# Two query tiles of the last pair transposed on TensorE in an attention kernel

**Trace summary.** One profiled execution on the slowest core, in us unless ns is written; L12 is line 12 of the kernel. 1 busy time (PEld: TensorE's weight loads), 2 busy tenths in 40 slices (PEclk: granted clock), 3 DMA queues, 4 the chain that ended last, 5 costly groups with the idle time before them and its releaser, 6 DMA issues.

```text
span 675.9 us, 10712 instructions
## 1 busy us (share of the span) xinstructions
PE 628.5 (93%) x3382; PEld 393.6 (58%) x3382; DVE 548.6 (81%) x797; ACT 363.6 (54%) x659; POOL 255.3 (38%) x312
## 2 busy tenths in 40 slices
PE   4999999999999999999999999999998786999996
PEld 3775565545565565655555566555654344688884
DVE  4889999999999999899999999899998826333334
ACT  5576566566665566556665565556564313333332
POOL 3662632264224632164226522363212405422224
PEclk9899999999999999999999999999999798899999
DMA  8079889888898899888997999888787981033221
GB/s 286 11 204 224 219 206 257 215 202 219 232 224 202 214 216 244 209 204 210 238 237 182 221 228 232 207 217 213 197 201 182 264 243 67 32 97 99 90 87 62
DMA packets 56099, 128.30 MB, mean 190 GB/s; under 512 B 15856, under 2 KB 20976, under 8 KB 55792
## 3 DMA queue, kind: packets, MB, share of 16 engines
q1 hardware_dynamic: 45296, 101.97, 59.2%
q10 hardware_dynamic: 10752, 25.70, 14.0%
HBM read 23.80 MB, written 1.05 MB: 37 GB/s over the span
## 4 chain that ended last, share of the span: by engine, by line
PE 55%; DVE 16%; SPq 11%; issue 5%; DMA 4%; ACT 4%; POOL 3%; ACTq 2%; DVEq 0%; POOLq 0%
PE tail L944 14%; PE slot L890 12%; SPq L387 10%; DVE st L745 7%; PE slot L1002 7%; PE slot L997 7%; PE tail L816 6%; PE slot L816 6%; DVE prob L734 4%; DMA pt<-st 2%; ACT prob L579 2%; PE tail L953 2%; ACTq L631 2%; DMA wq_raw<-in_wq 1%; PE slot L848 1%
## 5 line engine op out<-in xcount | busy, mean ns | idle before, releaser
L579 ACT ACTIVATE prob<-prob,negmax 128x896 f32<-128x896 f32 x224 | 233.6, 1043 | 199.0 <-DVE negmax L734 192.0
L734 DVE CUSTOM_DVE_ANT_0 prob<-slot,lower,negmax_old 128x896 f32<-128x896 f32 x224 | 246.2, 1135 | 24.8 <-PE slot L890 24.6
L745 DVE STREAM_TRANSPOSE st<-prob 128x896 f32<-128x896 f32 x224 | 235.3, 1089 | 11.5 <-DMA pt<-st 11.3
L944 PE MATMUL tail<-pt,val 128*64 128x512 f32 x784 | 183.9, 606 | 5.9 <-ACT outT_sb L610 4.7
L944 PEld LDWEIGHTS tail<-pt,val 128*64 128x64 f32 x784 | 51.5, 138 | 100.7 <-issue 93.7
L890 PE MATMUL slot<-k_hi,q_hi 64*128 64x448 f32 x448 | 94.6, 416 | 8.2 <-DVE negmax L734 4.3
L890 PEld LDWEIGHTS slot<-k_hi,q_hi 64*128 64x128 f32 x448 | 42.7, 184 | 75.6 <-issue 67.7
L890 PE MATMUL slot<-k_hi,q_lo 64*128 64x448 f32 x448 | 83.4, 364 | 0.0
L890 PE MATMUL slot<-k_lo,q_hi 64*128 64x448 f32 x448 | 83.1, 363 | 0.0
L467 POOL TENSOR_TENSOR total<-total,alpha 128x8 f32<-128x8 f32 x28 | 5.8, 207 | 186.1 <-ACT alpha L635 186.1
L489 POOL TENSOR_TENSOR k_lo<-k_raw,k_hi 128x896 fp32r<-128x896 f32 x27 | 57.1, 2114 | 3.9 <-POOL k_hi L486 0.2
(11 more groups left out here) (127 smaller groups left out, 846.0 us busy)
## 6 DMA issues: line engine op xcount, KB each, us to landing
pt<-st SPq DMA_DIRECT2D x672, 112.0 KB, 3.1
pt<-st ACTq DMA_DIRECT2D x224, 112.0 KB, 3.4
w_raw<-in_w SPq DMA_DIRECT2D x32, 256.0 KB, 2.8
x_raw<-in_x SPq DMA_DIRECT2D x13, 448.0 KB, 4.2
mask_raw<-in_mask SPq DMA_DIRECT2D x7, 448.0 KB, 4.8
mt_raw<-in_mt SPq DMA_DIRECT2D x2, 512.0 KB, 7.2
wo_raw<-in_wo SPq DMA_DIRECT2D x1, 1024.0 KB, 6.6
m_res<-in_mn SPq DMA_DIRECT2D x1, 1024.0 KB, 5.4
```

Of the source, the lines that this page charges most:

```text
L579: nc.scalar.activation(unit, unit, ACT.Exp, bias=negmax[:, p, u:u + 1], scale=-1.0, accum_out=psumrow[:, p, u:u + 1]).then_inc(exp_done, 1)
L734: nc.vector.tensor_tensor_reduce(out=prob[:, i % 2, h].rearrange("p (b n) -> p b n", b=2), in0=slot[:, j, :, :HALF], in1=lower[:, i].rearr ...
L745: nc.vector.transpose(st[:, g].rearrange("p b (h k) (t i) -> p h k b t i", h=2, t=2)[:, h, :, :, t2], prob[:, i % 2, h].rearrange("p (k b ...
L944: last = nc.tensor.matmul(outT[DH * h:DH * h + DH], val[:, val_at(i, parity ^ (p < 0)), head(p, h)], moving, start=(i == 0), stop=(i == KT ...
```

**Starting point.**

| what | value |
|---|---|
| median of 3 runs | 677.67 us (676.63 to 679.48) |
| span of the profiled execution | 675.9 us (no other time of that execution is at hand) |
| busy over the span: PE, DVE, ACT, POOL | 93%, 81%, 54%, 38% |
| mean granted TensorE clock | 0.983 |
| last scores of the last pair end on VectorE, last exponential ends on ScalarE | 533.9, 535.1 us |
| ScalarE's copy of 128x512 from PSUM (C) | 0.59 us |
| a run of 18 projection products, 128x512 each | 548.76 to 552.73 us |
| VectorE's steps between D of pair 3 and the first layer norm, 3 subtractions of weights | 565.12 to 566.92 us |

**Computes.**

```python
q = (M @ Wq.T).reshape(e, h, dh).transpose(1, 0, 2)        # e = 512 queries, h = 8 heads, dh = 64
kv = x @ Wkv.T + bkv                                        # n = 6250 keys, 256 inputs each
k, v = jnp.split(kv, 2, axis=-1)                            # each n x 512, split into heads as q is
sim = jnp.einsum('hid,hjd->hij', q, k) * dh ** (-0.5)
sim = jnp.where(mask, sim, -1000000000.0)
attn = jax.nn.softmax(sim, axis=-1)
out = jnp.einsum('hij,hjd->hid', attn, v)
out = out.transpose(1, 0, 2).reshape(e, h * dh)
out = out @ Wo.T + bo
m = layer_norm(out + M)
ffn = jax.nn.relu(m @ W1.T + b1) @ W2.T + b2                # hidden width 2048
z = layer_norm(ffn + m)
```

**Modification.** In the last chunk the last two query tiles of the last pair (t = 2, 3) no longer take the steps X, M and B. A new step P has TensorE transpose their 28 tiles of 128 x 128 from `prob` into PSUM, in 8 groups of at most 4 tiles; VectorE copies the 4 groups of t = 2 into `pt`, ScalarE the 4 groups of t = 3. B of the first two tiles comes after P. The rest of TensorE's list up to the last part of the projection is in a new order: W of pair 3 comes after the first two query tiles of the projection of pairs 0 and 1 instead of after all four, and the other projection steps are set between the later F and G steps.

```diff
@@ -41,6 +41,8 @@
 QUAD = 4
 LANES = P // QUAD
 PAIR_LANDED = 16 * QUAD * QUAD
+TURN_ORDER = ((2, 0), (2, 1), (2, 2), (3, 0), (3, 1), (3, 2), (3, 3), (2, 3))
+TURNS = -(-2 * KT // QUAD)
 
 
 
@@ -117,19 +119,21 @@
                     step = (kind, p - 1, i)
                 if first and step[1] < 0 or last and (kind in "JRQ" or step[1] == PAIRS) or not last and kind in "IO":
                     continue
+                if last and step in (("X", PAIRS - 1, 2), ("B", PAIRS - 1, 0)):
+                    continue
                 out.append(step)
                 if kind == "A" and last and step[1] >= 0:
                     out.append(("N", step[1], 0))
     if last:
         a, b = PAIRS - 2, PAIRS - 1
-        out.extend([("F", 1, 0), ("A", 1, 0), ("N", 1, 0)])
-        out.extend([("X", b, 3), ("M", b, 1), ("B", b, 1), ("Z", b, 0), ("I", b, 1), ("O", b, 1)])
-        out.extend([("G", 0, 0), ("T", 0, 0), ("D", 0, 0)])
-        out.extend([*(("W", a, kt) for kt in range(3)), ("G", 1, 0), ("T", 1, 0), ("D", 1, 0)])
-        out.extend([*(("W", a, kt) for kt in range(3, KT)), ("C", a, 0), ("Y", 0, 0), ("F", a, 0), ("A", a, 0), ("N", a, 0)])
-        out.extend([("Y", 0, 1), ("Y", 0, 2), ("Y", 0, 3), ("G", a, 0), ("T", a, 0), ("D", a, 0)])
-        out.extend([*(("W", b, kt) for kt in range(KT)), ("C", b, 0), ("Y", 1, 0), ("F", b, 0), ("A", b, 0), ("N", b, 0)])
-        out.extend([("Y", 1, 1), ("Y", 1, 2), ("Y", 1, 3), ("G", b, 0), ("T", b, 0), ("D", b, 0)])
+        out.extend([("P", 2, 0), ("P", 2, 1), ("F", 1, 0), ("P", 2, 2), ("G", 0, 0), ("T", 0, 0)])
+        out.extend([("A", 1, 0), ("P", 3, 0), ("P", 3, 1), ("P", 3, 2), ("P", 3, 3), ("N", 1, 0), ("D", 0, 0), ("P", 2, 3)])
+        out.extend([("B", b, 0), ("Z", b, 0), ("I", b, 1), ("O", b, 1)])
+        out.extend([*(("W", a, kt) for kt in range(4)), ("G", 1, 0), ("T", 1, 0), ("D", 1, 0)])
+        out.extend([*(("W", a, kt) for kt in range(4, KT)), ("C", a, 0), ("Y", 0, 0), ("F", a, 0), ("A", a, 0), ("N", a, 0)])
+        out.extend([("Y", 0, 1), *(("W", b, kt) for kt in range(KT)), ("C", b, 0), ("G", a, 0), ("T", a, 0), ("D", a, 0)])
+        out.extend([("Y", 0, 2), ("F", b, 0), ("A", b, 0), ("N", b, 0), ("Y", 0, 3), ("Y", 1, 0), ("G", b, 0), ("T", b, 0), ("D", b, 0)])
+        out.extend([("Y", 1, 1), ("Y", 1, 2), ("Y", 1, 3)])
         out.extend([("Y", 2, t) for t in range(QT)])
     return out
 
@@ -241,6 +245,7 @@
         v_filled, v_copied = sem("v_filled"), sem("v_copied")
         f_filled, acc_added = sem("f_filled"), sem("acc_added")
         pv_done = sem("pv_done")
+        turn_filled, turned = sem("turn_filled"), [sem(f"turned{t}") for t in (2, 3)]
         outT_copied = sem("outT_copied")
         acc_scaled = sem("acc_scaled")
         drop_ready, alpha_ready = sem("drop_ready"), sem("alpha_ready")
@@ -337,6 +342,17 @@
         def m_bank(t):
             bank = (slot[:, 2, 1], tail[:, 0], tail[:, 1])[t % 3]
             return bank.rearrange("p (k n) -> p k n", k=MC)
+
+        def turn_bank(t, i):
+            if t == 2:
+                return (slot[:, 0, 0], slot[:, 0, 1], outT, slot[:, 0, 0])[i]
+            return (slot[:, 1, 0], slot[:, 1, 1], slot[:, 2, 1], slot[:, 0, 1])[i]
+
+        def turned_blocks(t, i):
+
+            count = min(QUAD, 2 * KT - QUAD * i)
+            out = pt[:, move_buf(PAIRS - 1, 1), :, QUAD * i:QUAD * i + count, LANES * (t % 2):LANES * (t % 2) + LANES]
+            return out, turn_bank(t, i)[:, :P * count].rearrange("p (k a n) -> p a k n", k=count, a=QUAD)
 
         def gather_bank(p):
             return slot[:, 2, p % 2]
@@ -609,6 +625,12 @@
                             act.wait_ge(f_filled, n)
                         nc.scalar.copy(outT_sb[:].rearrange("p (g t a i) -> p g a t i", g=2, a=QUAD, t=2),
                                        outT.rearrange("p (g a t i) -> p g a t i", g=2, a=QUAD, t=2)).then_inc(outT_copied, 1)
+                    if kind == "P" and p == 3:
+                        if i == 0:
+                            act.wait_ge(pv_done, KT * (pair_no(c, 1) + 1))
+                        act.wait_ge(turn_filled, TURN_ORDER.index((p, i)) + 1)
+                        blocks, src = turned_blocks(p, i)
+                        nc.scalar.copy(blocks, src).then_inc(turned[1], 1)
                     if kind == "T":
                         act.wait_ge(aoT_filled, p + 1)
                         nc.scalar.activation(ao2[0][:, p], gather_bank(p), ACT.Identity, bias=bv_sb[:, p:p + 1]).then_inc(aohi, 1)
@@ -756,6 +778,12 @@
                         dve.wait_ge(acc_added, n + 1)
                         dve.wait_ge(inv_ready, p + 1)
                         nc.vector.tensor_tensor(by_head(acc[:, p]), by_head(acc[:, p]), per_head(inv, p), ALU.mult).then_inc(norm_ready, 1)
+                    if kind == "P" and p == 2:
+                        if i == 0:
+                            dve.wait_ge(pv_done, KT * (pair_no(c, 1) + 1))
+                        dve.wait_ge(turn_filled, TURN_ORDER.index((p, i)) + 1)
+                        blocks, src = turned_blocks(p, i)
+                        nc.vector.tensor_copy(blocks, src).then_inc(turned[0], 1)
                     if kind == "D":
                         dve.wait_ge(aohi, p + 1)
                         nc.vector.scalar_tensor_tensor(out=ao2[1][:, p], in0=gather_bank(p), scalar=bv_sb[:, p:p + 1], in1=ao2[0][:, p],
@@ -934,8 +962,14 @@
                                 pe.wait_ge(outT_copied, n)
                             else:
                                 pe.wait_ge(v_copied, 4)
-                            for g in range(2):
-                                pe.wait_ge(landed[move_buf(p, g)], PAIR_LANDED * moves(c, p))
+                            pe.wait_ge(landed[move_buf(p, 0)], PAIR_LANDED * moves(c, p))
+                            if c == CHUNKS - 1 and p == PAIRS - 1:
+                                for t in range(2):
+                                    pe.wait_ge(turned[t], TURNS)
+                            else:
+                                pe.wait_ge(landed[move_buf(p, 1)], PAIR_LANDED * moves(c, p))
+                            if c == CHUNKS - 1 and p == PAIRS - 2:
+                                pe.wait_ge(turned[0], 3)
                         if p == 0:
                             pe.wait_ge(v_copied, KT * c + i + 1)
                         first_buf = move_buf(p, 0)
@@ -952,8 +986,28 @@
                         for t in range(QT):
                             last = nc.tensor.transpose(tp[:, P * t:P * t + P], outT_sb[:, P * t:P * t + P], ident[:])
                         last.then_inc(f_filled, 1)
+                    if kind == "P":
+                        t, first = p, QUAD * i
+                        count = min(QUAD, 2 * KT - first)
+                        h_last = (first + count - 1) // KT
+                        pe.wait_ge(exp_done, U * pair_no(c, PAIRS - 1) + 2 * t + h_last + 1)
+                        if t == 2 and i == 0:
+                            j, before = unit_use(c, PAIRS - 1, 2, 1)
+                            pe.wait_ge(drained[j], before + 1)
+                        if t == 2 and i == 2:
+                            pe.wait_ge(outT_copied, pair_no(c, 1) + 1)
+                        if t == 2 and i == 3:
+                            pe.wait_ge(turned[0], 1)
+                        if t == 3 and i == 3:
+                            pe.wait_ge(turned[0], 2)
+                        for m in range(count):
+                            h, kt = divmod(first + m, KT)
+                            last = nc.tensor.transpose(turn_bank(t, i)[:, P * m:P * m + P], prob[:, t % 2, h, P * kt:P * kt + P], ident[:])
+                        last.then_inc(turn_filled, 1)
                     if kind == "G":
                         pe.wait_ge(norm_ready, p + 1)
+                        if p == 1:
+                            pe.wait_ge(turned[1], 3)
                         if p == 0:
                             emptied = dict(unit_use(c, PAIRS - 1, t, h) for t in range(QT) for h in range(2))
                             for j in range(RING):
```

**Estimate beforehand.** TensorE bounds the kernel almost throughout, but a chain over several engines sets the time at the change. There 14 us of TensorE work plus 3.85 us make about 17.8 instead of 21.7 us: 673.8 us, range 671.8 to 676.2.

**After the run.** Faster: a run takes 0.97% less time than it did.

The kernel after took 670.93 us (median of 4 runs, 670.49 to 672.57) against 677.15 us before in the same comparison (4 runs, 676.5 to 679.48): ratio 0.9903, 95% interval 0.9882 to 0.9925. Timed again, 6 runs beside 17 of before, it took 672.18 us against 677.54 us, ratio 0.9938 (0.9917 to 0.9958). That ratio is not the quotient of the two medians (0.9921): by it the kernel is 4.2 us faster, by the medians 5.4 us. The two intervals overlap between 0.9917 and 0.9925, that is 5.1 to 5.6 us less.

What follows compares the result with a forecast made beforehand.

Steps and rivals of the forecast that it cites:

- the mechanism: Around the last pairs: removing two VectorE block transposes and 16 DMAs shortens a chain of waits over several engines; 3.9 us less.
- the term behind the second-last pair's multiplication: From that multiplication's end to the first layer norm: about 17.8 us instead of 21.7, the whole gain of 3.9 us.
- The copies out of PSUM: After the new TensorE transposes: 8 copies of about 0.6 us each over two engines, claimed to hide.
- Layer norm and feed-forward: Behind the changed stretch: both should keep their length; no gain or loss claimed.
- the term ahead of it: Up to the end of the second-last pair's multiplication: near 545 us, as before; added work pays for the lost clock dip.
- The transposes: Ahead of the second-last pair's multiplication: 28 on TensorE, about 4.4 us at full clock, most before 537.5 us in idle time.
- The multiplication itself with the gathering of pair 1 in it and small waits: Second-last pair: 6.2 us for the multiplication, plus pair 1's gathering and small waits, ending near 545 us if clock stays up.
- The prediction's way to the other side: Clock falls to 0.50, transposes and multiplication end at 547 us, later work or copy waits take 2 us; about 677.5 us.

**Why the prediction was wrong in size and right in mechanism.**

The forecast was 673.8 us with a range of 671.8 to 676.2 us, 3.9 us less than before. The kernel took 670.93 us in the first comparison, just below the range, and 672.18 us when timed again. The direction and the mechanism held, the size was too small. How much too small rests on the first comparison (6.2 us less) and on the stretches of the traces (5.5 us less); by the ratio of the second comparison, 0.9938, the gain is 4.2 us (2.8 to 5.6), which the forecast would fit too.

**The main cause of the gain** is that the last pair's last two query tiles no longer pass through VectorE's block transposes and 16 DMAs, together with the new order that this allows. The stretch from the last pass over the scores to the first layer norm was 32.97 us and is 27.46 us. Of these 5.5 us, 3.4 us lie ahead of the projection, which starts 9.66 us after the last pass instead of 13.08 us: ScalarE no longer issues DMAs until 544.5 us and so makes its splits before the second-last pair's multiplication with the values ends, and that multiplication itself runs at full clock. The other 2.1 us lie behind it (17.80 instead of 19.89 us) and come from the order (with the new transposes and the old order they are 19.94 us): the last pair's multiplication starts 13.1 us after the last pass instead of 19.6 us, ahead of half of the projection of the first two pairs.

Neither part does it alone. With only the new order the kernel took 677.1 us (ratio 1.001): TensorE waited 0.98 us for the last DMA and started the last pair 4.6 us later than in the kernel after. With only the transposes on TensorE and the old order it took 675.21 us (ratio 0.9961). Both together gave 0.9903 and, timed again, 0.9938. The stretch is 32.48 us with the order alone and 30.24 us with the transposes alone.

**Right: the term behind the second-last pair's multiplication.** The prediction summed 17.8 us from the end of that multiplication to the first layer norm, against 21.7 us. The trace shows 17.73 us against 21.65 us (the layer norm starts at 566.84 us before, and not at 566.92 us as it was read). The copies out of PSUM hid, as said: that multiplication starts as soon as the transposes are through. Layer norm and feed-forward kept their length (109.1 us before, 108.9 us after). The projection starts without its wait of 1.75 us, and the last pair's normalisation and split now run beside other projection products, where the old order left TensorE idle for 1.56 us. This term is the forecast 3.9 us.

**Wrong: the term ahead of it.** This is the step that failed. The prediction let the second-last pair's multiplication end near 545 us, as before, since the added transposes would cost what the full clock gives back, so that nothing was left of either. It ends 9.73 us after the last pass instead of 11.32 us, 1.6 us earlier: the transposes delay its start by only 0.4 us (2.77 instead of 2.38 us), and it runs 2.0 us shorter. Two sizes were off:

- The transposes. Their cost was put at 4.4 us, seven times the 0.63 us of a group of four. Each of the transposes is 0.27 us long, but in a run the next starts 0.11 us after the last: 28 back to back took 3.2 us. Twelve of them also lie in idle time ahead of the last pass; with these moved behind it the multiplication started 1.1 us later and the kernel took 673.98 us instead of 672.18 us. So the multiplication starts 2.8 us after the last pass, where the prediction's sum leaves 3.6 us (537.5 less 533.87).
- The multiplication itself with the gathering of pair 1 in it and small waits: the sum leaves 7.5 us (537.5 to 545), and it takes 6.96 us at full clock. Before, partly at 1.2 GHz, it took 8.94 us.

Together 0.9 + 0.5 us of the 1.6; the rest is rounding of 545.19 to 545. With this term the sum is 5.5 us and the forecast would have been 672.2 us, inside the range. The remaining 1.2 us to 670.93 us are not shown to come from the change: the profiled execution of before was already 0.75 us later than that of after ahead of anything changed, and the median of the repeat, 672.18 us, is where the sum puts it.

**The clock alone gains nothing, but the full gain needs it.** The prediction's way to the other side was that the clock falls over the transposes and the second-last pair's multiplication. It did not fall there. In the kernel before a full clock is worth nothing by itself: with 20 useless transposes, whose output nothing reads, in TensorE's idle time it stayed at 1.00 and the kernel took 678.55 us (ratio 1.0017), since the projection waits for ScalarE, which issues DMAs until after 544 us. In the kernel after nothing stands between that multiplication and the projection, so there its clock counts. Twelve of its products took 4.78 us before, mostly at half clock, and 2.79 us after; with the same fall in the kernel after, the gain would be about 3.5 us instead of 5.5 us, an estimate from these rows that no run tested.

Whether the change itself moves the fall is open. In the kernel before and with the new order alone the clock is at 0.50 for almost 7 us from about where the last scores end (533.5 to 540.3 us before); in all four traces with the new transposes it fell between 522 and 530 us instead, where TensorE is not what VectorE waits for. But one of the two kernels with useless transposes had that early fall as well, ahead of everything added to it, and the kernel with twelve of the new transposes moved away kept 1.00 through 1.88 us of idle time.

The Trainium skill, "TensorE: Matmul & The Clock Gate", Part 4 (PE-mode transpose), says that the full clock does not engage for transposes. In the run with useless transposes the clock was 1.00 across them and throughout 516 to 544 us, which does not bear that out; but it was at 1.00 already when they began, and no run here shows whether it would rise under transposes.

**ScalarE's issuing was a wait, but not the last one.** With its last four DMAs issued behind the splits (and the idle time filled) the projection started 2.2 us earlier, the last pair's multiplication then waited 0.85 us for its DMAs, and the kernel took 677.68 us (ratio 0.9997). In its profiled execution the last normalisation also took 2.45 us longer than alone, beside GpSimd's addition of the bias, which SyncE's DMAs make late.

Open: in three kernels the second-last pair's DMAs landed 3.1 to 3.4 us after the last pass instead of the 2.4 to 2.5 us before and with the order alone. These are the two with useless transposes and the one with the new transposes and the old order. By the rows it puts the start of that pair's multiplication 0.6 to 0.8 us later there. Its cause is not known.

**What to carry to other kernels.**

Take the cost of a run of short TensorE instructions from the distance between two of them in a long run, not from the length of a small group: 28 transposes of 128 x 128 in float32 cost 3.2 us here, not 4.4 us. When added work is said to pay for something gained, work out both sides: here 0.4 us were paid for 2.0 us. When a late transfer holds an ordered engine's list, removing the transfer and reordering the list must be counted together: alone they gave 2.3 us and nothing, together about 5.5 us. And measure such a stretch from an event at its own start, since traces with the same code up to that event came to it up to 1.75 us apart.

**What the runs showed of the hardware that was not expected.**

In these traces a VectorE operation that reads two tensors from SBUF, and that starts while GpSimd adds or subtracts two tensors, ends only 0.55 us after GpSimd does; one that takes an input from PSUM is not held up. The normalisation of `acc` (128x512, both inputs in SBUF) takes 0.69 us alone, 1.20 us where it meets the end of GpSimd's addition of the bias, and 3.14 us where it falls into the middle. The addition into `acc` from PSUM keeps 0.69 us in the same place. Timeline of the kernel before, where the two just miss each other:

```profile
557.44 4.57 POOL L518 TENSOR_TENSOR m_res<-m_res,bo_sb 128x2048 f32<-128x2048 f32 x1 [11.09 <-DMA b_sb<-in_b]
...
561.23 0.69 DVE L752 TENSOR_TENSOR acc<-acc,tail 128x512 f32<-128x512 f32 x1 [6.16 <-PE tail L953]
...
562.13 0.69 DVE L758 TENSOR_TENSOR acc<-acc,inv 128x512 f32<-128x512 f32 x1
```

GpSimd ends at 562.01 us and the normalisation starts at 562.13 us. In the kernel with 20 useless transposes and ScalarE's last four DMA issues behind the splits GpSimd's 4.57 us began at 558.73 us and the normalisation at 560.71 us; it ended at 563.85 us, 0.55 us after GpSimd. With the new order alone GpSimd ended at 560.90 us and the normalisation, of 1.20 us, at 561.45 us. The feed-forward part of the kernel before shows the same, and the other way round:

```profile
583.30 1.84 POOL L524 TENSOR_TENSOR hid_lo<-hid,hid_hi 128x512 fp32r<-128x512 f32 x1 [4.04 <-DVE hid_hi L800]
583.30 0.69 DVE L775 TENSOR_TENSOR w_lo<-w_raw,w_hi 128x512 fp32r<-128x512 f32 x1
...
583.91 1.77 DVE L779 TENSOR_TENSOR w_lo<-w_raw,w_hi 128x512 fp32r<-128x512 f32 x1
```

GpSimd's subtraction, 1.30 us elsewhere, takes 1.84 us where VectorE starts at the same time with 0.69 us; VectorE's next subtraction of this kind then takes 1.77 us and ends at 585.68 us, again about 0.55 us after GpSimd (585.14 us). So it looks as if one of the two waits for the other to end, rather than both running slower; that is read from these rows and was not tested by itself.

The change also moves this addition out of the way: with 16 DMAs fewer, SyncE loads the bias earlier, and GpSimd adds it from 547.65 to 552.18 us, when VectorE has nothing of this kind to do. The Trainium skill, "GPSIMD Engine Reference", section 1 (Specifications), has the rule: the SBUF interface is shared with VectorE, with contention for instructions that have two SBUF inputs. The rows agree, and give the price in this kernel, up to 2.45 us on a 0.69 us operation.
